# A transformer layer on eight cores: the last output half by token halves, a float16 sixth query chunk, and a rearranged normalization

**Profile.** How to read it: one execution, slowest core, us unless ns; L and a number is a source line. 1 busy time by engine, 2 the same in 40 slices (tenths; PEclk the granted TensorE clock), 3 DMA queues, 4 the chain that set the end, 5 groups by cost and what they waited for, 6 DMA issues and landing times.

```text
span 302.8 us, 3725 instructions; the slowest of 8 cores (298.9 to 302.8 us)
## 1 busy us (share of the span) xinstructions
PE 287.0 (95%) x1342; PEld 151.1 (50%) x1342; DVE 234.7 (77%) x317; ACT 189.9 (63%) x264; POOL 160.9 (53%) x89
## 2 busy tenths in 40 slices
PE   7899999999999999999999999999999799999991
PEld 7533334444637866444444457885444334444440
DVE  1399999845989888888769878899999998442244
ACT  1448877775967402366456576886999976555530
POOL 0277578999970821899773140053075139992000
PEclk9999999999999999999999999999999979999998
DMA  7924686698140559531600402500000000033007
GB/s 132 335 99 77 199 265 101 155 265 281 50 139 0 158 92 198 144 39 35 160 13 2 140 2 70 207 0 2 0 0 0 3 0 1 2 139 140 0 0 277
DMA packets 25538, 29.68 MB, mean 98 GB/s; under 512 B 18480, under 2 KB 18608, under 8 KB 24496
## 3 DMA queue, kind: packets, MB, share of 16 engines
q1 hardware_dynamic: 25520, 29.45, 35.2%
HBM read 21.05 MB, written 4.19 MB: 83 GB/s over the span
## 4 chain that ended last, share of the span: by engine, by line
PE 60%; DVE 18%; ACT 8%; DMA 5%; issue 4%; POOL 2%; DVEq 1%; SPq 0%; ACTq 0%; POOLq 0%
PE ring L113 15%; PE ring L115 15%; PE ring L114 15%; DMA w<-in_fc_t 2%; DMA staged<-in_wqkv_t 2%; PE qv_bank L113 2%; PE qv_bank L115 2%; PE qv_bank L114 2%; ACT ring L887 2%; PE ring L1561 2%; DVE w_lo L1192 2%; DVE tokens L1257 2%; ACT w_hi L685 1%; PE norm_bank L115 1%; PE norm_bank L113 1%
## 5 line engine op out<-in xcount | busy, mean ns | idle before, releaser
L1298 DVE SCALAR_TENSOR_TENSOR h_lo<-ring,mlp_scales,h_hi 128x512 f16<-128x512 f32 x32 | 23.8, 748 | 24.4 <-ACT h_hi L685 24.2
L887 ACT ACTIVATE ring<-ring,fc1b,mlp_scales 128x512 f32<-128x512 f32 x32 | 23.9, 746 | 16.0 <-PE ring L115 15.9
L1177 DVE SCALAR_TENSOR_TENSOR w<-fc_staged,interp_taps,w 128x512 f32<-128x512 f32 x24 | 28.3, 1177 | 0.5
L113 PE MATMUL ring<-ek_hi,mt 128*128 128x512 f32 x64 | 25.6, 400 | 0.0
L115 PE MATMUL ring<-ek_hi,mt 128*128 128x512 f32 x64 | 24.9, 390 | 0.0
L114 PE MATMUL ring<-ek_lo,mt 128*128 128x512 f32 x64 | 24.9, 390 | 0.0
L113 PE MATMUL ring<-xn_hi,wq_hi 128*128 128x512 f16 x64 | 24.3, 380 | 0.6 <-ACT e_tmp L767 0.6
L113 PE MATMUL ring<-ll_hi,w_hi 128*128 128x512 f16 x64 | 24.7, 385 | 0.0
L113 PE MATMUL ring<-gq,xt_hi 128*128 128x512 f16 x64 | 24.3, 379 | 0.3 <-DMA xt_lo<-xn_lo 0.3
L115 PE MATMUL ring<-ll_hi,w_lo 128*128 128x512 f16 x64 | 24.5, 383 | 0.0
L114 PE MATMUL ring<-ll_lo,w_hi 128*128 128x512 f16 x64 | 24.5, 383 | 0.0
(11 more groups left out here) (260 smaller groups left out, 784.6 us busy)
## 6 DMA issues: line engine op xcount, KB each, us to landing
fc_staged<-in_fc_rows SPq DMA_DIRECT2D x8, 1024.0 KB, 7.3
tokens<-in_x SPq DMA_DIRECT2D x2, 2048.0 KB, 15.5
out_dram<-tokens SPq DMA_DIRECT2D x8, 512.0 KB, 3.1
w<-in_fc_t SPq DMA_DIRECT2D x2, 1024.0 KB, 8.5
centred<-in_x SPq DMA_DIRECT2D x1, 1024.0 KB, 12.0
staged<-in_wqkv_t SPq DMA_DIRECT2D x1, 1024.0 KB, 13.6
staged_v<-in_wqkv_t SPq DMA_DIRECT2D x1, 1024.0 KB, 5.9
wp<-in_wproj_t SPq DMA_DIRECT2D x1, 1024.0 KB, 6.2
```

The costliest lines, as they stand in the source:

```text
L113: nc.tensor.matmul(out, a_hi, b_hi, start=start, stop=False, skip_group_check=skip)
L887: nc.scalar.activation(hbank[i % RING], hbank[i % RING], ACT.Gelu, bias=fc1b[:, g:g + 1], scale=w1_undo).then_inc(h_act.sem, 1)
L1177: stt(to, fc1_st[:, u % 2, i, :], coef[:, m, i:i + 1], to, ALU.mult, ALU.add).then_inc(tap, 1)
L1298: stt(h_lo[:, i % RING, :], hbank[i % RING], h_by, h_hi[:, i % RING, :], ALU.mult, ALU.subtract).then_inc(h_lo_r.sem, 1)
```

**Timings so far.**

- time, median of 3 runs: 304.94 us (304.54 to 306.18)
- time of the profiled execution: 305.49 us
- its span (slowest core, core 6): 302.8 us
- spans of the eight cores: 298.9 to 302.8 us
- mean granted clock, core 6 / core 4: 0.991 / 0.998
- busy PE / DVE / ACT / POOL: 287.0 / 234.7 / 189.9 / 160.9 us
- store of one output row, issue to landing, median: 3.1 us
- PE clock on core 6, 243 to 246 us / 240 to 243 us: 0.50 / 0.98

**Task.**

```python
x = x + conv(_ln_c(x))           # w_qkv; softmax of k over tokens, of q over each head's channels
                                 # qv = q v^T; out = w_proj (qv k) + b_proj
t = tokens(x)
t = t + ffn(_ln_t(t))            # norm over channels, per token
# ffn: Haar bands over (token pair, channel pair); the low band is interpolated to 512,
# h = gelu(ll_up @ fc1_w.T + fc1_b)   hidden 2048
# ll_new = h @ fc2_w.T + fc2_b        256 outputs, then the inverse Haar step
```

**Modification.** Four parts:

1. The sixth query chunk of the first image (t = 5) is multiplied in float16 parts, after gram chunk 2. The second half of the query weight's split and the third pair of normalized chunks change places on ScalarE and GpSimd; the fourth scale moves up on VectorE; the V scale moves up by one piece.
2. In the MLP, weight part 2 is split at step 6 and part 3 at step 8, before at 8 and 9.
3. ScalarE no longer squares the second image's guess of the inverse deviation. VectorE multiplies by it twice; the second half's step moves from step 9 to step 10 and its low band to step 11.
4. Of output bank m = 1 of the second image, steps 24 to 31 are left out of the loop. The sum of steps 16 to 23 is added to rows 2 and 3 at steps 29 and 30, and steps 24 to 31 are summed at the end in two halves of 256 token pairs, each added to its half row. The last eight hidden tiles get buffers of their own (`late_hi`, `late_lo`), so they wait for no earlier tile.

```diff
-RAW = 6
+RAW = 5
-MLP_W2_HIGH, MLP_W2_LOW, MLP_BAND_KEPT = {2: 1, 5: 2, 6: 3}, {3: 1, 8: 2, 9: 3}, (13, 14)
+MLP_W2_HIGH, MLP_W2_LOW, MLP_BAND_KEPT = {2: 1, 5: 2, 6: 3}, {3: 1, 6: 2, 8: 3}, (13, 14)
+DEFERRED, LATE, FILL, PART_ROWS = 2 * G - 2 * RING, 2 * G - RING, 2 * G - 2 * RING + 2, (29, 30)
...
+        def hidden_at(i):
+
+            r = i % RING
+            if i < LATE:
+                return h_hi[:, r, :], h_lo[:, r, :]
+            return late_hi[:, r, :], late_lo[:, r, :]
+        end_bank = [ring[1][:, h, 0:T2 // 2] for h in range(2)]
...
             weight_low(Q_PART, (0,))
+            weight_low(Q_PART, (1,))
             first_low(2)
-            weight_low(Q_PART, (1,))
             first_low(3)
...
-                act.wait_ge(norm.guessed, h + 1)
-                nc.scalar.activation(square, r, ACT.Square).then_inc(norm.guess_sq, 1)
+                if norm is not t1:
+                    act.wait_ge(norm.guessed, h + 1)
+                    nc.scalar.activation(square, r, ACT.Square).then_inc(norm.guess_sq, 1)
...
             q_high(0, 2)
+            weight_high(Q_PART, (1,))
+            first_high(2)
             weight_bound(K_PART)
-            first_high(2)
-            weight_high(Q_PART, (1,))
+            first_high(3)
             q_high(0, 3)
-            first_high(3)
...
+            def newton_twice(norm, bank, h, eps, r):
+
+                dve.wait_ge(norm.guessed, h + 1)
+                stt(bank, bank, eps, r, ALU.add, ALU.mult).then_inc(norm.guess_err, 1)
+                dve.wait_ge(norm.guess_err, 2 * h + 1)
+                tt(bank, bank, r, ALU.mult).then_inc(norm.guess_err, 1)
+                dve.wait_ge(norm.guess_err, 2 * h + 2)
+                stt(bank, bank, 3.0, r, ALU.subtract, ALU.mult).then_inc(norm.inv_dev, 1)
...
                 if i == MLP_GUESS:
-                    newton(t1, stat[0], 0, LN_T_EPS, guess_rows[0])
+                    newton_twice(t1, stat[0], 0, LN_T_EPS, guess_rows[0][0])
                     low_band(t1, 1, 0)
-                    newton(t1, stat[1], 1, LN_T_EPS, guess_rows[1])
                 if i == MLP_BAND:
+                    newton_twice(t1, stat[1], 1, LN_T_EPS, guess_rows[1][0])
+                if i == MLP_BAND + 1:
                     low_band(t1, 1, 1)
...
-            for j in range(J):
+                if i in PART_ROWS:
+                    kept_part(2 + PART_ROWS.index(i))
+            for j in range(2):
                 result(j)
+            for j in range(2, J):
+                result_part(j, 0)
+            for j in range(2, J):
+                result_part(j, 1).then_inc(z_r[1], 1)
...
             gram_chunk(0, 1)
-            raw_query(5, range(J))
             gram_chunk(0, 2)
+            chunk(0, RAW)
             weight_spread(K_PART)
...
                 if i >= LAG and i < 2 * G - 1:
-                    for m in range(MT):
-                        last = fc2(i - LAG, m)
-                    last.then_inc(h_used.sem, 1)
-
-            for m in range(MT):
-                for i in range(2 * G - 1 - LAG, 2 * G):
-                    last = fc2(i, m)
+                    fc2(i - LAG, 0)
+                    if i - LAG < DEFERRED:
+                        fc2(i - LAG, 1).then_inc(h_used.sem, 1)
+
+            for i in range(2 * G - 1 - LAG, 2 * G - 1):
+                fc2(i, 0)
+            for i in range(DEFERRED, FILL):
+                fc2_end(i, 0)
+            fc2(2 * G - 1, 0).then_inc(o_done, 1)
+            for h in range(2):
+                for i in range(DEFERRED if h else FILL, 2 * G):
+                    last = fc2_end(i, h)
                 last.then_inc(o_done, 1)
```

More of the change, by code:

```diff
@@ L137, in __init__ @@
         self.guessed = sem("guessed")
-        self.guess_sq = sem("guess_squared")
+        if tag != "t1":
+            self.guess_sq = sem("guess_squared")
         self.guess_err = sem("guess_error")
@@ L180, in program @@
         k_gain = sb("k_gain", [P, PAIRS])
-        inv_col = sb("inv_col", [P, RAW])
+        inv_col = sb("inv_col", [P, 2 * FIRST])
         q_max = sb("q_max", [P, 2, HEADS])
@@ L217, in program @@
             h_lo = sb("h_lo", [P, RING, T2], F16)
-            sb("skip_ek_hi", [P, 2, N])
+            late_hi = sb("late_h_hi", [P, RING, T2], F16)
+            late_lo = sb("late_h_lo", [P, RING, T2], F16)
             sum1_hi = sb("sum1_hi", [P, N], F32R)
@@ L395, in program @@
         h_used = cnt("h_used", G)
-        o_done = sem("last_out_full")
+        o_done, row_parted = sem("last_out_full"), sem("row_part_added")
         z_r = [sem(f"z_ready{b}") for b in range(B)]
@@ L889, in hidden @@
                 act.wait_ge(h_act.sem, i + 1)
-                if i >= RING:
+                if RING <= i < LATE:
                     act.wait_ge(h_used.sem, i - RING + 1)
-                copy(h_hi[:, i % RING, :], hbank[i % RING], scale=h_by).then_inc(h_hi_r.sem, 1)
+                copy(hidden_at(i)[0], hbank[i % RING], scale=h_by).then_inc(h_hi_r.sem, 1)
             first_square(0)
@@ L1295, in hidden_low @@
                 dve.wait_ge(h_hi_r.sem, i + 1)
-                if i >= RING:
+                if RING <= i < LATE:
                     dve.wait_ge(h_used.sem, i - RING + 1)
-                stt(h_lo[:, i % RING, :], hbank[i % RING], h_by, h_hi[:, i % RING, :], ALU.mult,
-                    ALU.subtract).then_inc(h_lo_r.sem, 1)
+                hi, lo = hidden_at(i)
+                stt(lo, hbank[i % RING], h_by, hi, ALU.mult, ALU.subtract).then_inc(h_lo_r.sem, 1)
             def merge(m):
@@ L1306, in merge, with add_out, kept_part, result_part @@
                     ALU.add).then_inc(merged, 1)
+            def add_out(j, bank, ts):
+                n = ts.stop - ts.start
+                row = xb[:, 1, j, 2 * ts.start:2 * ts.stop].rearrange("p (t s) -> p t s", s=2)
+                return stt(row, bank.unsqueeze(2).broadcast_to((P, n, 2)), out_undo, row, ALU.mult, ALU.add)
+            def kept_part(j):
+                dve.wait_ge(h_used.sem, DEFERRED)
+                dve.wait_ge(z_base, j + 1)
+                add_out(j, obank[1][1], slice(0, T2)).then_inc(row_parted, 1)
             def result(j):
-                m = j // 2
-                dve.wait_ge(o_done, m + 1)
+                dve.wait_ge(o_done, 1)
                 dve.wait_ge(z_base, j + 1)
-                row = xb[:, 1, j, :].rearrange("p (t s) -> p t s", s=2)
-                stt(row, obank[1][m].unsqueeze(2).broadcast_to((P, T2, 2)), out_undo, row, ALU.mult,
-                    ALU.add).then_inc(z_r[1], 1)
+                add_out(j, obank[1][0], slice(0, T2)).then_inc(z_r[1], 1)
+            def result_part(j, h):
+                dve.wait_ge(o_done, 2 + h)
+                dve.wait_ge(row_parted, j - 1)
+                return add_out(j, end_bank[h], slice(h * T2 // 2, h * T2 // 2 + T2 // 2))
             for t in range(2):
@@ L1340, in _ @@
             q_low(0, 2)
+            first_scale(3)
             q_normal(0, 3)
             weight_diagonal(K_PART)
-            first_scale(3)
             q_shift_chunk(0, 4)
@@ L1353, in _ @@
                     weight_scale(K_PART)
+                if t == 7:
+                    weight_scale(V_PART)
                 q_normal(0, t)
-            weight_scale(V_PART)
             q_low(0, CHUNKS - 1)
@@ L1536, in chunk @@
                         pe.wait_ge(xs1, 2)
-                if b == 0 and t % 2 == 0:
+                if b == 0 and (t % 2 == 0 or t == RAW):
                     pe.wait_ge(xlo0, t // 2 + 1)
@@ L1659, in _ @@
             gram_chunk(0, 1)
-            raw_query(5, range(J))
             gram_chunk(0, 2)
+            chunk(0, RAW)
             weight_spread(K_PART)
             for b in range(B):
-                for t in range(1 if b else RAW, CHUNKS):
+                for t in range(1 if b else RAW + 1, CHUNKS):
                     chunk(b, t)
@@ L1772, in fc2, with fc2_end @@
                 ms = slice(m * P, m * P + P)
-                last = split3(nc, obank[b][m], w2_hi[:, g, ms], w2_lo[:, g, ms], h_hi[:, i % RING, :],
-                              h_lo[:, i % RING, :], g == 0, g == G - 1)
-                return last
+                hi, lo = hidden_at(i)
+                return split3(nc, obank[b][m], w2_hi[:, g, ms], w2_lo[:, g, ms], hi, lo, g == 0,
+                              g == G - 1 or m == 1 and i == DEFERRED - 1)
+            def fc2_end(i, h):
+                g, ts = i % G, slice(h * T2 // 2, h * T2 // 2 + T2 // 2)
+                pe.wait_ge(h_lo_r.sem, i + 1)
+                pe.wait_ge(merged, MT)
+                hi, lo = hidden_at(i)
+                return split3(nc, end_bank[h], w2_hi[:, g, P:2 * P], w2_lo[:, g, P:2 * P], hi[:, ts], lo[:, ts],
+                              i == DEFERRED, i == 2 * G - 1)
             for i in range(2 * G):
```

**Outcome.** The edit saved 1.7% of the run time.

The time fell from 304.80 us (median of 4) to 300.15 us (median of 4, 299.56 to 300.69): the ratio is 0.983, 95% interval 0.9804 to 0.9856. The profiled execution of after took 300.69 us with a span of 298.9 us on its slowest core, core 1; the eight spans are 295.4 to 298.9 us (before 298.9 to 302.8 us).

What follows compares the result with a forecast made beforehand. The prediction took TensorE, busy 95% of the span, to bound the kernel. Gains of 1.3 (first part), 1.1 (MLP), 0.7 (end) and 0.4 us (clock) sum to 3.5 us: 301.4 us from 304.94, range 299.3 to 303.4.

Steps and rivals of the forecast that it cites:

- First part: Sixth and seventh query chunks: float16 chunk of 2.6 us and weight part moved ahead start the seventh near 45.1, saving 1.3 us.
- later waits would not take it back: After the query chunks: VectorE and ScalarE later wait for TensorE, so the 1.3 us should carry.
- MLP: TensorE's 2.04 us wait for a low hidden part: moving weight parts and one Newton step keeps 1.1 us.
- the sums of the variance late by about 1.1 us: MLP: the weight part moved to step 6 delays the sums that the variance matmuls need by about 1.1 us.
- two extra products on VectorE: MLP: VectorE has no slack there, and two extra products add 1.4 us.
- this part ready about 1 us before it is wanted: MLP: moving weight parts and one Newton step frees the low hidden part about 1 us before it is wanted.
- The risk of a clock loss at new waits: Variance and second image's low band: waits over 1.5 us each halve the clock some 4 us, giving 306 us; slower: 0.04.
- The forecast gave 0.4 us for it: MLP: 0.4 us gained for the clock, where this core ran at half clock behind the old wait.
- End: After TensorE's end: halves leave 1.3 us of VectorE instead of two rows of 2.48 us; 0.7 of 1.2 us kept.
- matmuls of 256 columns: End, halves of the last output: each such matmul should take 0.108 us, so TensorE's end stays the same.
- stores that overlap: End: the stores already overlap, so of 1.2 us only 0.7 is kept.

**Why the prediction was right.**

The forecast was 301.4 us (299.3 to 303.4); measured were 300.15 us. The mechanism held in kind at all three places, and two of them gave more than forecast: 4.65 us in all against 3.5.

- **First part, forecast 1.3 us, measured 1.32 us.** Two things shrink: the sixth query chunk takes 2.6 us in float16 where it took 3.5 us raw, and the seventh no longer waits for GpSimd's low part, which ended at 46.39 us in the trace of before. Neither brings it alone: the order without the cheaper chunk gave 0.84 us, and the cheaper chunk in the old order lost 0.47 us. On all eight cores the stretch around it shrank by 1.32 us, and with this part alone the mean span of a core fell by 1.31 us. The forecast that later waits would not take it back held: the next 180 us did not change by 0.05 us.
- **MLP, forecast 1.1 us, measured 1.80 us. This is the term that was mis-sized, and the weight part moved to step 6 is the main cause of the measured gain.** TensorE waited about 2 us for the low part of a hidden tile, behind two weight parts and the Newton steps in VectorE's queue. The forecast let the weight part at step 6 make the sums of the variance late by about 1.1 us, and kept only 1.1 us of the wait. The sums did come 0.88 us later, but they had been ready 1.30 us before TensorE asked (medians of eight cores), so 0.42 us of lead was left and TensorE paid nothing. The part takes only 1.27 us at step 6, where GpSimd is idle; at its old step, under GpSimd's adds, it took 2.48 us. With 2.48 us the sums would have been about 0.8 us late (an estimate: 0.88 + 2.48 - 1.27 - 1.30). With the weight parts moved and nothing else, the wait (1.88 to 2.06 us on the eight cores) fell to 0.23 to 0.42 us, the stretch by 1.64 us and the time by 2.3 us, from 304.58 to 302.30 us. The other half of this place, the squares off ScalarE and the later second Newton step, gave nothing when made alone (304.44 us): TensorE then still waited 1.3 to 1.5 us for the same tile and 0.2 us at a new place. On top of the moved weight parts it gave 0.16 us. Two smaller steps were off as well. The forecast charged two extra products on VectorE, 1.4 us, but only one of them (0.70 us) runs ahead of that tile's low part. And it had this part ready about 1 us before it is wanted; in the trace it was 0.34 us, which sufficed.
- **The risk of a clock loss at new waits did not come, since no new wait of that size came.** The old wait cost more than its length now and then. Of the 40 cores traced with the weight parts and Newton steps at their old places (five kernels), 6 waited 2.04 to 2.07 us, and on 4 of these TensorE then ran at half clock and lost another 1.7 us; on none of the 34 that waited 1.88 to 1.98 us, nor of the 8 that waited 1.3 to 1.5 us with the Newton step moved alone, nor of the 16 with the weight parts moved. The metric is the slowest of eight cores, so this counts more often than once in ten. The forecast gave 0.4 us for it. The runs bear out the kind; its share in the time was not measured by itself. In the mean span it is worth about 0.17 us (an estimate: 4 / 40 of 1.7 us). The mean span fell by 4.29 us and the mean of the slowest span by 4.58 us (302.93 to 298.35).
- **End, forecast 0.7 us, measured 1.0 us at VectorE's end and 1.3 to 1.4 us in the time.** TensorE pays 0.06 us for matmuls of 256 columns: they follow each other every 0.109 us, the forecast had 0.108. The Trainium skill, "TensorE: Matmul & The Clock Gate", section "Back-to-back issue gap", gives N / 2.4 + 2.5 ns for an isolated matmul, by which 256 columns take 109 ns and 512 columns 216 ns. Here that holds in a stream of weight loads and matmuls too (0.109 and 0.216 us). For such a stream the same section states about 131 ns at 512 columns; the trace does not agree, and the measurement decides. VectorE's rest fell from 2.52 to 1.45 us. The forecast took off 0.5 us for stores that overlap. With the end alone the mean span fell by 1.34 us and the time by 1.4 us, and from VectorE's end to the end of the span it took 4.81 us on average with the new end and 4.66 us with the old one, so nothing of that size was given back. Why the span gained 0.3 us more than VectorE's end is open: the time of the last stores varies by 3 us between cores.

The sum of the stretches is 1.32 + 1.80 - 0.06 + 1.07 = 4.13 us, the mean span fell by 4.29 us and the time by 4.65 us. The parts made alone sum to 4.8 us of mean span (1.31 + 1.34 + 2.07 + 0.12), 0.5 us more than the whole change; the standard error of this difference is about 0.4 us (an estimate from the spread of the single spans), so no help or hindrance between the parts is shown.

**What to carry to other kernels.**

An instruction's duration in a profile belongs to its neighbours too: before an instruction is moved, look at what the other engines do at the old and at the new place. Moving one weight part of VectorE's queue out of GpSimd's busy time, to a place where the result behind it had 1.3 us to spare, brought more here than any other part of the change. A delay is charged to TensorE only after the lead of what is delayed has been read from the trace. A cheaper operation pays only if its operands are ready: the float16 chunk lost 0.47 us by itself and gained 0.48 us behind a new order, so cost and order belong in one experiment. For a kernel on many cores, compare stretches between fixed instructions core by core; the spans of single executions hide a microsecond in their starts and their last stores.

**What the runs showed of the hardware.**

- The split of a weight part on VectorE (128x1024, float16 from two float32 sources in SBUF) takes 1.27 us when GpSimd is idle. Wholly under GpSimd's adds of two tensors it takes 2.48 us in the kernel before and 3.02 us in the one after, the same on every core within 0.03 us, and 1.93 to 1.95 us under other GpSimd work around step 3. The low part of a hidden tile, which reads one source from PSUM, stays at 0.74 to 0.75 us at either time. The Trainium skill, "GPSIMD Engine Reference", section "8. Key points", says that the two engines share their SBUF interfaces and that VectorE instructions with two SBUF inputs contend; the traces agree, and under the adds the price here is a factor of 2.0 to 2.4. What sets the factor was not tested.
- After a wait of 2 us of TensorE the granted clock fell to half on some cores and not on others that ran the same instructions. Behind the wait of the query chunk, 2.06 to 2.08 us on all eight cores, it fell on 3 (21.3 to 21.4 us for the stretch instead of 19.68 us, 1.7 us more). Behind the MLP wait it fell on 4 of the 6 cores that waited 2.04 to 2.07 us and on none of the 34 that waited 1.88 to 1.98 us. So such a wait can have a second price of 1.7 us on single cores; what decides it among cores with equal waits is open.
